# Bias and sums matmuls in one block each per step, with twelve places for folded products

## What was changed

Both stacks of bias matmuls of a step are issued as one block after unit 6 (before: after units 1 and 5, in the last step after 0 and 1). The sums of both halves of a step are issued as one block after unit 2 of the next step (before: after unit 7 of the step itself, and after unit 3, in the last step 2, of the next); the last step's first half comes after its last unit. `folded` has 12 places instead of 8. The four transposes of the second image pair move two units later, and stand ahead of the block of their unit.

```diff
-T_AT = {16: 0, 20: 1, 24: 2, 28: 3}
+T_AT = {18: 0, 22: 1, 26: 2, 30: 3}
...
-SUMS_B, SUMS_A, BIAS_AT = 3, 7, (1, 5)
-LAST_SUMS_B, LAST_BIAS_AT = 2, (0, 1)
+SUMS_AT, BIAS_AT = 2, 6
+FOLDED = 12
...
-        folded = sb("folded", [128, 8, N])
+        folded = sb("folded", [128, FOLDED, N])
...
-                if u >= 8:
-                    pool.wait_ge(osum_done, (u - 8) // 4 + 1)
-                pool.tensor_tensor(folded[:, u % 8, :], prod[:, u % 2, 0, :], prod[:, u % 2, 1, :],
+                if u >= FOLDED:
+                    pool.wait_ge(osum_done, (u - FOLDED) // 4 + 1)
+                pool.tensor_tensor(folded[:, u % FOLDED, :], prod[:, u % 2, 0, :], prod[:, u % 2, 1, :],
                                    ALU.add).then_inc(fold_done, 1)
...
-                    if n % GP == (SUMS_B if e + 1 < EALL else LAST_SUMS_B) and e > 0:
+                    if n % GP == SUMS_AT and e > 0:
                         gather(e - 1)
...
-                    terms = [prod[:, 1, h, :] for h in range(HALVES)] if last else [folded[:, 4 * half + i, :]]
+                    terms = [prod[:, 1, h, :] for h in range(HALVES)] if last else [folded[:, (GP * e + 4 * half + i) % FOLDED, :]]
...
                     taps(p, n)
                     e, i = E * p + n // GP, n % GP
-                    if i == (SUMS_B if e + 1 < EALL else LAST_SUMS_B) and e > 0:
-                        sums(e - 1, 1)
-                    for stack, at in enumerate(BIAS_AT if e + 1 < EALL else LAST_BIAS_AT):
-                        if i == at:
-                            bias(e, stack)
-                    if i == SUMS_A:
-                        sums(e, 0)
                     if more and n in T_AT:
                         transposes(p + 1, T_AT[n])
                     if more and n in RED_AT:
                         reduce(p + 1, RED_AT[n])
+                    if i == SUMS_AT and e > 0:
+                        sums(e - 1, 0)
+                        sums(e - 1, 1)
+                    if i == BIAS_AT:
+                        bias(e, 0)
+                        bias(e, 1)
...
             pe.wait_ge(o_read, EALL - 1)
+            sums(EALL - 1, 0)
             keep_warm(WARM_LAST, Obank[EALL % 2])
             sums(EALL - 1, 1)
```

## The program it belongs to

```python
x = x + _L0_conv_ref(_gn(x), ...)      # 3x3, sign(x) * sign(w), scaled by channel
x = x + _L1_conv_ref(_gn(x), ...)
# the involution: 16 groups of 4 channels, 49 taps
r = relu(batch_norm(einsum('oc,bchw->bohw', w_r, x) + b_reduce))      # 64 -> 16 channels
ker = einsum('oc,bchw->bohw', w_s, r) + b_span                        # 16 -> 49*16
for ki in range(K):
    for kj in range(K):
        out = out + xp[:, :, :, ki:ki + H, kj:kj + W] * ker[:, :, ki * K + kj][:, :, None]
```

## Baseline

| | |
|---|---|
| time, median of 3 runs | 239.67 us (239.55 to 241.8) |
| the profiled execution's own time | 240.01 us |
| its span on the slowest core | 238.2 us (cores 233.4 to 238.2) |
| PE busy | 218.5 us (92%), 2219 matmuls |
| DVE busy | 179.2 us (75%) |
| POOL busy | 139.5 us (59%) |
| ACT busy | 62.9 us (26%) |
| chain that ended last | POOL 41%, PE 19%, issue 14%, DMA 14%, DVE 5% |

### One profiled run, no edit

One profiled execution on the slowest core, in us unless ns is written; L12 is line 12 of the kernel. 1 busy time (PEld: TensorE's weight loads), 2 busy tenths in 40 slices (PEclk: granted clock), 3 DMA queues, 4 the chain that ended last, 5 costly groups with the idle time before them and its releaser, 6 DMA issues.

```text
span 238.2 us, 5327 instructions; the slowest of 8 cores (233.4 to 238.2 us)
## 1 busy us (share of the span) xinstructions
PE 218.5 (92%) x2219; PEld 104.0 (44%) x2219; DVE 179.2 (75%) x230; ACT 62.9 (26%) x72; POOL 139.5 (59%) x160
## 2 busy tenths in 40 slices
PE   7759999995898889999999999999999999999882
PEld 3324457751343334445534434444434444434441
DVE  2495889943489978886178788788887889987934
ACT  2252667264000852123330101101011510151050
POOL 5045024000366777773578989989989875697600
PEclk9967999999799999999999999999999999999995
DMA  5992083929994995999999988969859223163232
GB/s 104 269 302 60 15 189 75 243 80 302 324 332 172 228 329 191 276 301 303 309 304 240 307 250 209 334 155 306 220 213 330 80 77 80 58 254 77 41 154 117
DMA packets 14520, 48.88 MB, mean 205 GB/s; under 512 B 1726, under 2 KB 7279, under 8 KB 14319
## 3 DMA queue, kind: packets, MB, share of 16 engines
q1 hardware_dynamic: 8400, 40.48, 55.2%
q10 hardware_dynamic: 6096, 8.06, 13.1%
HBM read 34.87 MB, written 12.48 MB: 199 GB/s over the span
## 4 chain that ended last, share of the span: by engine, by line
POOL 41%; PE 19%; issue 14%; DMA 14%; DVE 5%; ACT 4%; SPq 1%; ACTq 1%; POOLq 0%; DVEq 0%
POOL folded L587 41%; PE ybank L776 6%; PE ybank L875 5%; DMA patches<-parts_dram 4%; DMA xs<-x_dram 3%; DMA parts_dram<-parts 3%; DVE prod L1184 2%; PE obank L890 2%; ACT parts L650 2%; DMA sums_dram<-osb 2%; DMA signs<-sums_dram 2%; PE obank L776 1%; ACT blocks L709 1%; PE obank L906 1%; PE ybank L955 1%
## 5 line engine op out<-in xcount | busy, mean ns | idle before, releaser
L587 POOL TENSOR_TENSOR folded<-prod 128x448 f32<-128x448 f32 x111 | 125.9, 1155 | 61.6 <-DVE prod L1184 61.6
L1184 DVE TENSOR_TENSOR prod<-ybank,relu 128x896 f32<-128x896 f32 x112 | 118.1, 1087 | 29.9 <-PE ybank L875 27.2
L875 PE MATMUL ybank<-patches,wspan 120*64 120x448 f16 x896 | 98.1, 358 | 6.8 <-DMA patches<-parts_dram 4.0
L875 PEld LDWEIGHTS ybank<-patches,wspan 120*64 120x64 f16 x896 | 45.4, 110 | 62.7 <-DVE prod L1184 21.5
L681 ACT ACTIVATE osb<-obank,alpha 128x448 f32<-128x448 f32 x13 | 8.3, 635 | 93.3 <-PE obank L906 93.3
L890 PE MATMUL obank<-patches,wbias 120*32 120x448 f16 x448 | 27.1, 363 | 0.0
L906 PE MATMUL obank<-folded,esum 128*32 128x448 f32 x222 | 26.8, 551 | 0.0
L776 PE MATMUL ybank<-signs,convw 128*128 128x448 bf16 x63 | 14.9, 405 | 2.2 <-ACT signs L621 2.2
L890 PEld LDWEIGHTS obank<-patches,wbias 120*32 120x32 f16 x448 | 9.5, 97 | 15.2 <-issue 10.8
L666 ACT ACTIVATE relu<-ybank,red_bias,red_scale 64x392 f32<-64x392 f32 x16 | 12.2, 761 | 13.9 <-PE ybank L856 13.5
L856 PE MATMUL ybank<-xn,wred 64*32 64x196 f32 x256 | 14.6, 588 | 0.6 <-ACT relu L666 0.6
(11 more groups left out here) (117 smaller groups left out, 129.8 us busy)
## 6 DMA issues: line engine op xcount, KB each, us to landing
patches<-parts_dram SPq DMA_DIRECT2D x28, 960.0 KB, 10.1
xs<-x_dram SPq DMA_DIRECT2D x8, 392.0 KB, 8.8
parts_dram<-parts SPq DMA_DIRECT2D x3, 1024.0 KB, 8.6
sums_dram<-osb ACTq DMA_DIRECT2D x13, 224.0 KB, 5.2
signs<-sums_dram ACTq DMA_DIRECT2D x13, 224.0 KB, 4.9
out_dram<-xs SPq DMA_DIRECT2D x2, 896.0 KB, 3.6
parts_dram<-parts ACTq DMA_DIRECT2D x3, 512.0 KB, 6.8
blocks<-signs SPq DMA_DIRECT2D x4, 290.0 KB, 4.7
```

Of the source, the lines that this page charges most:

```text
L587: pool.tensor_tensor(folded[:, u % 8, :], prod[:, u % 2, 0, :], prod[:, u % 2, 1, :], ALU.add).then_inc(fold_done, 1)
L875: mm = pe.matmul(bank("unit", p, n)[64 * t:64 * t + 64, h, 0:N], wspan[0:ROWS, stack, 2 * gp + t, h, :], of_group(e, stack, 2 * gp + t), s ...
L1184: dve.tensor_tensor(prod[:, u % 2].rearrange("m h (n c) -> m h n c", c=GC), bank("unit", p, n)[:, :, 0:N].rearrange("m h (n c) -> m h n c" ...
```

## A guess before measuring

TensorE was taken to bound the steady steps, with GpSimd's folds limiting the gain. Steady steps 3 us, first image pair's steps 1 us and the end 0.5 us made 4.5 us: 235.2 us, range 232 to 239.

## Timing with the edit

Faster: a run takes 2.7% less time than it did.

The changed kernel takes 233.92 us (median of 4 runs, 233.36 to 234.56) against 239.61 us before: ratio 0.9733, 95% interval 0.9702 to 0.9764, 5.7 us less.

The account below looks back on a forecast made before the run.

Parts of the forecast that it names:

- The price of a block: TensorE, steady steps: each change of shape costs about 0.13 us beyond the matmuls; four blocks fewer save 0.52 us per step.
- The cap on the step: GpSimd, steady steps: back-to-back folds, 2.42 us per two, let the step shrink only from 10.05 to 9.7 us, some 0.37 us.
- the twelve places: `folded` buffer: twelve places keep GpSimd from waiting for the later sums; no separate size given.
- The steady steps: Eight steady steps, each shorter by 0.37 us, were to gain 3 us.
- the 1 us of the forecast: First image pair's steps, broken up by transposes and reductions: perhaps 1 us gained in all.
- The end: Last step: bias no longer stands before the preceding step's sums, but its own sums come later; only 0.5 us gained.
- The feared wait: Sums wait 0.6 us for a fold in each of 13 steps, transposes starve VectorE: 242 us; slower given 0.11.

## Afterwards

### Why the prediction held in its total, and where its steps were off

The forecast was 235.2 us; 233.9 us came out. The gain of 5.7 us has two causes. TensorE changes half as often between taps and inserted blocks, which gave 0.43 us in each of six steady steps, 2.6 us, and most likely the larger part of 1.7 us in the five steps before them, where the transposes moved too; and the bias of the last step no longer stands ahead of the sums that close the kernel, which gave 1.8 us (all on core 5, whose first taps started 0.6 us later and whose span fell by 5.1 us). The forecast had the weight between the two wrong: it counted the steady steps too high and the end too low, and that its total came as near as it did is in part luck.

**The price of a block: right.** The forecast read from the trace before that each change between taps and an inserted block costs TensorE about 0.13 us beyond its matmuls, so that four blocks less per step free 0.52 us. After the change TensorE's own step, measured where nothing holds it up, is 9.56 us (sums at 119.50, 129.06 and 138.62 us) against 10.05 before: 0.49 us. With either the bias or the sums put back in two blocks the steady step was 9.91 us, between 9.64 with both merged and 10.05 with none, so the number of blocks counts and not which kind is merged. The Trainium skill (TensorEngine Tiling (Array Packing), Tiling Modes) says that a change of the array's tiling mode, not of the tile alone, drains TensorE. The traces agree in that a change between 64-column taps and 32-column blocks costs about 0.13 us; no run here separates the drain from another fixed cost of a block.

**The cap on the step: right in size, not in its cause.** The forecast took GpSimd's folds, back to back at 2.42 us a pair, as a floor of 9.7 us per step. The step settled at 9.64 us, with a fold every 1.205 us. With 16 bias matmuls per step left out it stayed at 9.64 us, so TensorE no longer sets it. But GpSimd alone does not set it either: where it did not wait, a fold started 1.10 us after the one before. The 2.42 us hold a wait for VectorE. A product of 1.09 us, a fold of 1.14 us and 0.18 us for handing the buffer over and back make 2.41 us for two units, because there are two `prod` buffers. The forecast had measured the pace of this loop and put it down to one engine, so its number held although its reason did not. That a third buffer would let the step fall to TensorE's 9.56 us (folds 1.10 us apart would make 8.8 us a step) is argued, not tried. With eight places for folded products instead of twelve, 0.69 us of waiting for a place on GpSimd made the step 0.69 us longer and the kernel slower than before the change (244.38 against 240.49 us). So the twelve places are a condition of the gain, as the forecast had it.

**The steady steps: right per step, too many counted.** "8 steady steps x 0.37 = 3 us" gained 0.43 us a step, but in six steps only, 2.6 us. The two with most output transposes lost 0.45 us. In them VectorE also adds the results to the image; it is busy 23.3 of 24.3 us there (22.1 of 24.0 before), and TensorE waits for it three times, 1.1 us in all. That the longer blocks are the reason is argued, not tried. The first five steps gave 1.7 us, more than the 1 us of the forecast; how much of that the later place of the second pair's transposes gave was not tried.

**The end: the mis-sized term.** "I count only 0.5 us there" was wrong; the last step and the end gained 1.8 us on the core that was compared. The last step's bias no longer stands ahead of the sums whose store, reload and rearrangement close the kernel. The forecast saw that but set against it that the last step's own sums come later. They do not: in both kernels they stand behind the taps of the last unit and start 0.88 us after them (223.37 and 224.25 us before, 219.64 and 220.52 us after). TensorE had been waiting for the rearranged blocks (0.56 us before its closing transposes), and that wait is gone. Moving this bias alone in the kernel before gained 2.0 us (238.53 against 240.49), and putting it back alone in the changed one cost 2.3 to 3.2 us (237.15 us, where the changed kernel by its ratios would take 234.9 or 234.2 us). Part of it is TensorE's clock. Before, eight closing transposes ran in 1.91 us, with the granted clock at 0.71 of full from 230 to 232 us and 0.50, the lower level of 1.2 GHz, from there on, after TensorE had been idle for 0.56 us from 228 to 230 us. After, the same eight took 1.08 us with the clock still at 1.00, and 1.08 us as well where only the last step's bias was moved. The Trainium skill (TensorE: Matmul & The Clock Gate, What's actually happening) calls the throttled clock the default state, which activity releases; the trace agrees in that the clock fell after idle time, and the fall cost 0.83 us in those transposes.

**The feared wait did not matter.** The forecast's way to a slower kernel was that the sums block would wait 0.6 us per step for the fold of the last unit. It waited five times in the 60 us of the steady stretch, 1.2 us in all and 0.2 us at most.

What stays open: with the bias alone put back in two blocks the kernel took 240.46 us, more than its step of 9.91 us explains. The two cores that were late lost about 4 us in which TensorE waited, up to 2.8 us at a time, for ScalarE's read of `obank`, behind the DMA of earlier sums; why those landings were late on some cores and not on others was not tried.

### What to carry to other kernels

Where an engine issues several kinds of short blocks in program order, fit its durations as a fixed part plus a part per instruction: the fixed part times the blocks saved is what merging can give, and the pace of the work behind it caps it. Read that pace from the starts of several instructions, and look at the gaps between them: here it was not one engine's own rate but a product, a fold and two hand-overs around two buffers, which no busy share names. Merged blocks consume later, so the places ahead of them must grow with them, or the wait falls on the engines that are about to become the limit. Look at the last step by itself: work that stands ahead of the transfer which closes the kernel can be worth its full length (here two bias blocks of 0.87 us each), and here it gave about a third of the whole gain.

### What the runs showed of the hardware that was not expected

Handing a buffer over took 0.08 us from VectorE to GpSimd and 0.10 us back, 0.18 of the 2.41 us that two units take.

At the shorter step the DMA of the sums became visible: ScalarE's read of `obank` never waited for the reload's DMA from 100 to 215 us before, and after the change that DMA ended idle time of ScalarE on every core, 19.4 to 37.1 us in all. The change itself is saved by slack: its bias after unit 6 waited 0.4 us at a time at most. With the bias after unit 1 the delay cost TensorE up to 2.8 us at a time and about 4 us in all on two cores of eight.
